# A graph kernel on one core: one stage stores two tables per pair instead of three, and another stage forms the sum of rows that was the third

## The chip, the cores and the metric

One Trainium2 chip, one of its cores. The metric is the device time of one execution in microseconds (us); 50,000 nodes and 25,000 edges are given. The kernel before takes 4420.27 us, the median of three runs from 4418.27 to 4423.72.

## The reference, cut to what matters

```
h = relu(layernorm(x));  x = x + L0(h, edges)        # graph convolution, tanh of normalised rows
h = relu(layernorm(x));  x = x + L1(h, edges)        # two relational attention layers, each ends in relu
h = relu(layernorm(x));  x = x + L2(h, edges)        # edge interaction
h = relu(layernorm(x));  x = x + L3(h, edges)        # attention over neighbours, below
L3: n = layernorm(h) * ln_g + ln_b
    out1, out2 = attention over edges and a loop of each node, with W1 and W2
    result = h + elu(concat(out1 + b1, out2 + b2)) @ Wu + bu
```

The layer norm has an epsilon of 1e-5 and runs over the 128 features. L3 itself adds its input `h`, so the output of a node is x + h + elu(...) @ Wu + bu.

Most nodes are no edge's target. Such a node takes nothing from L1's edges but relu(bias), and nothing at all from L2. For it the rows are simple: x1 is x after L0, z = x1 + relu(b1), hh = relu(layernorm(z)), n = layernorm(hh), and its output is z + hh + elu(n ... ) @ Wu + bu. The kernel computes these rows densely for all nodes and overwrites the rows of nodes that have edges at its end.

## The kernel before

The program is a line of stages, each with a barrier behind it. Two of them matter here.

**The woven stage** (`layer0_edges`, L1014, tiles named `e_`) runs from about 628 to 1355 us. It weaves two kinds of work: 50 edge blocks of 512 edges (L0's sums over edges), and 49 pairs of node tiles, a pair being 1024 nodes as a tile of 128 partitions by 8 rows by 128 features, with two members (halves) of four rows each. One turn holds one stage of each of four edge blocks (`edges(0)` to `edges(4)`, the lag in turns behind the load) and of three or four pairs (`pair(0)` to `pair(3)`). The order inside a turn is written out by hand for each engine. Turns 6 to 45 are a loop that is unrolled four times; the rest is written out.

For a pair the stage loads x1 (`e_xin<-tab`), DVE adds relu(b1) to give z (`e_z`, L1141), takes its statistics (`e_stz`, `e_mvz`), ACT makes 1/sqrt(var) (`e_rz`, L577 and L578), DVE makes minus mean times that (`e_nm`, L1168), ACT makes hh (`e_hh`, L1201). In the next turn's terms, DVE takes the statistics of hh (`e_sth`, `e_mvh`), ACT makes `e_rh`, and DVE normalises both members into n (`e_n`, L584 through `normalise`). POOL adds z and hh (`e_zh`, L1098). SP's queue stores hh, z + hh and n in three tables in HBM: `hr`, `zh_s` and `nr` (L1064).

For an edge block POOL gathers source and target rows (`e_zs`, `e_zd`), PE turns them (`e_pS`), DVE scans (`e_agg`, L1127), PE adds in `e_pY`, ACT makes tanh by three passes (`e_et`, L1220 to L1223), DVE makes x1 of the block (`e_x`, L1162) and its statistics (`e_sx`, `e_mx`), ACT `e_rx`, DVE `e_yx`, PE turns that (`e_pX`), ACT takes relu (`e_hTx`), PE multiplies, and ACT copies the result (`e_pq`, L1211). ACT also squares and sums `e_pY` for the next turn (`e_junk`, L1231).

**The output stage** (`gat_rows`, L2131, tiles named `q_`) runs from about 3368 to 3864 us with the same weave. For a pair it loads n (`q_n<-nr`) and the sum z + hh (`q_base<-zh_s`, L2169). DVE adds the biases to the sum (L2216). PE turns n, DVE applies ln_g and ln_b (`q_nT`), PE multiplies with W1 and W2 (`q_pO`), ACT takes exp and relu (`q_eo`, `q_ro`), DVE joins them (`unit`, L2202), PE multiplies with Wu (`q_pU`), DVE adds that to the base (`total`, L2208), and SP stores to `out` (L2161). For 50 edge blocks POOL gathers rows of n (`q_rows`, L741) and PE and ACT make the source rows.

In both stages a semaphore is waited for in the form `x.now()` (this block's own), `x.back(k)` (the one k blocks earlier, for reuse of a buffer), `one()` and `one_back(k)` for semaphores that rise once per pair rather than once per member.

Of the kernel before, what the change touches and what calls it, by code (L numbers as in the profile page):

```python
# [1010 lines left out]
def layer0_edges(nc, g):  # L1011
# [5 lines left out]
    nd = events(g, "nb_", "z sz rz nm hh zz sh rh nn".split())  # L1017
    s_v, s_a, s_0 = g.sem("e0_v"), g.sem("e0_a"), g.sem("e0_zero")
    two_sems = lambda n: [g.sem(f"e0_{n}{k}") for k in range(2)]
    l_s, l_k, w_x, w_q, l_n, w_o, w_h, w_n = (two_sems(n) for n in ("ls", "lk", "wx", "wq", "ln", "wo", "wh", "wn"))  # L1020
    l_d = [g.sem(f"e0_ld{k}") for k in range(4)]
    with ctx:
# [23 lines left out]
        def _(sp):  # L1046

            def turn(pair, edges):
# [25 lines left out]
            for k in range(2):  # L1074
                sp.wait_ge(w_x[k], 16 * len(range(k, Line.COUNT, 2)))
                sp.wait_ge(w_q[k], 16 * len(range(k, Line.COUNT, 2)))
                for w in (w_o, w_h, w_n):
                    sp.wait_ge(w[k], 16 * len(range(k, Pair.COUNT, 2)))

        @block.gpsimd  # L1080
        def _(pool):
            braid.credit_pairs(pool, nd.zz)

            def turn(pair, edges):
                b = edges(0)
                if b:
                    s = b.slot(2)
                    wait_alone(g, pool, ed.ti, b.back(2))
                    wait_alone(g, pool, ed.cp, b.back(2))
# [12 lines left out]
            braid.written_out(turn)

        @block.vector
        def _(v):
# [6 lines left out]
            def turn(pair, edges):  # L1112
# [36 lines left out]
                if n2:
# [978 lines left out]
def gat_rows(nc, g):  # L2128
# [9 lines left out]
    with ctx:
# [14 lines left out]
        def _(sp):  # L2153

            def turn(pair, edges):
# [484 lines left out]
```

## Time and profile before

| | |
|---|---|
| time, median of three | 4420.27 us |
| the profiled execution's own time | 4440.37 us |
| its span | 4438.7 us |
| mean granted clock of TensorE | 0.821 |
| PE, PEld, DVE, ACT, POOL busy | 68%, 39%, 77%, 49%, 47% |
| DMA | 627.71 MB, 142 GB/s over the span |
| hr, zh_s, nr stored from the woven stage | 49 transfers of 512 KB each |

The busy shares are means over all stages and say little on a change in two of them. Each stage is read from its own stretch of the timeline. In timeline rows the first number is the start in us from the span's start and the second the length; a row with xN merges N instructions. What stands in brackets is how long the engine was idle before and what ended it; "issue" means that the profile shows no release.

### The profile page before, as it was taken

The page shows a single profiled execution, that of the slowest core. Times are in us where ns is not written, and L with a number is a line of the kernel's source. Part 1 is how long each engine was busy: PE and PEld are TensorE (multiplying, and loading weights), DVE is VectorE, ACT ScalarE, POOL GpSimd, SP SyncE. Part 2 cuts the span into 40 slices and gives each one's busy share as a digit, 9 for nine tenths or more (in the row PEclk, how much of TensorE's full clock was granted, in tenths as well). Part 3 has the DMA queues.
Part 4 walks back from the last instruction along what each step waited for, and adds up shares of the span by engine and source line. Part 5 has one row for each costly group of instructions (what it writes and reads, how often), then busy time and mean ns, then how long its engine had stood idle before and what let it go on. Part 6 is the DMA issues. An engine that isn't in the chain of part 4 may idle for free. (4 is left out here: it accounts for less than half of the span.)

```text
span 4438.7 us, 67467 instructions
## 1 busy us (share of the span) xinstructions
PE 3028.4 (68%) x12342; PEld 1728.7 (39%) x12342; DVE 3396.4 (77%) x9927; ACT 2153.8 (49%) x5600; POOL 2094.9 (47%) x2258
## 2 busy tenths in 40 slices
PE   5956644444445999478999224888886999706886
PEld 1255533333332444123444112555553666503443
DVE  6978858888886888675555685888884666697997
ACT  0057756776662222162222355766664666504554
POOL 0057767777774555006553002555544555203566
PEclk9967767677767999788999555989887999958998
DMA  2079967767773222174222496444444565503332
GB/s 51 2 210 285 286 207 230 230 223 228 230 225 89 64 62 61 40 229 86 60 62 47 131 245 164 116 118 122 118 120 131 196 200 194 170 0 112 113 112 87
DMA packets 621013, 627.71 MB, mean 141 GB/s; under 512 B 167332, under 2 KB 494590, under 8 KB 614468
## 3 DMA queue, kind: packets, MB, share of 16 engines
q1 hardware_dynamic: 572900, 523.78, 39.4%
q0 software_dynamic: 48000, 102.76, 9.6%
q14 instruction: 84, 0.69, 0.0%
q8 instruction: 29, 0.48, 0.0%
HBM read 333.97 MB, written 296.91 MB: 142 GB/s over the span
## 5 line engine op out<-in xcount | busy, mean ns | idle before, releaser
L1410 PE MATMUL r_pM<-r_masked,wr 128*128 128x512 f32 x1600 | 750.0, 622 | 55.2 <-DVE r_masked L1361 31.5
L1361 DVE SCALAR_TENSOR_TENSOR r_masked<-r_typ,r_hT 128x512 f32<-128x512 f32 x800 | 493.8, 689 | 241.4 <-ACT r_hT L1388 164.0
L1410 PEld LDWEIGHTS r_pM<-r_masked,wr 128*128 128x128 f32 x1600 | 308.7, 199 | 426.7 <-issue 326.1
L1252 PE MATMUL e_pY<-ident,e_agg 128*128 128x128 f32 x400 | 134.0, 438 | 370.3 <-issue 246.7
L741 POOL DMA_INDIRECT q_rows<-nr,row_x x200 | 258.0, 1290 | 209.4 <-PE q_pT L590 149.8
L2431 POOL DMA_INDIRECT out<-o_base,o_at_o x200 | 241.6, 1208 | 162.1 <-DVE o_base L2472 93.8
L741 POOL DMA_INDIRECT r_xs<-h_tab,r_at_s x200 | 216.1, 1080 | 87.7 <-issue 51.8
L741 POOL DMA_INDIRECT r_xs<-tab,r_at_s x200 | 214.1, 1071 | 89.1 <-issue 52.3
L1252 PEld LDWEIGHTS e_pY<-ident,e_agg 128*128 128x128 f32 x400 | 106.9, 327 | 382.3 <-issue 305.1
L590 PE MATMUL g_pT<-ident,g_hT 128*128 128x128 f32 x400 | 96.0, 384 | 226.5 <-ACT g_hT L1792 177.1
L1006 PE MATMUL na_pZ<-w,na_aT 128*128 128x128 f32 x784 | 159.6, 386 | 117.7 <-ACT na_aT L988 117.6
L741 POOL DMA_INDIRECT i_hs<-hr,i_at_s x200 | 194.5, 972 | 87.9 <-issue 50.4
L741 POOL DMA_INDIRECT e_zs<-xz,src_c x200 | 191.1, 955 | 70.1 <-issue 60.7
L2239 ACT ACTIVATE q_eo<-q_pO,b 128x512 f32<-128x512 f32 x196 | 134.8, 688 | 181.9 <-PE q_pO L2274 147.9
L741 POOL DMA_INDIRECT e_zd<-xz,dst_c x200 | 192.8, 964 | 53.5 <-issue 48.5
L1006 PEld LDWEIGHTS na_pZ<-w,na_aT 128*128 128x128 f32 x784 | 147.3, 289 | 131.0 <-ACT na_aT L988 113.1
L1388 ACT ACTIVATE r_hT<-r_pS 128x512 f32<-128x512 f32 x100 | 59.6, 596 | 273.8 <-PE r_pS L590 261.3
L2274 PE MATMUL q_pO<-q_nT,w 128*128 128x512 f32 x392 | 187.7, 602 | 5.2 <-issue 5.2
L590 PEld LDWEIGHTS g_pT<-ident,g_hT 128*128 128x128 f32 x400 | 61.6, 191 | 301.3 <-ACT g_hT L1792 118.3
L1098 POOL TENSOR_TENSOR e_zh<-e_z,e_hh 128x512 f32<-128x512 f32 x98 | 139.0, 1438 | 75.0 <-ACT e_hh L1201 60.8
L1903 POOL COPY i_at_s<-row_x 128x4 int32 (+1 forms) x50 | 9.4, 187 | 347.8 <-PEq L715 327.8
L2208 DVE TENSOR_TENSOR q_base<-q_pU,q_base 128x512 f32<-128x512 f32 x98 | 67.8, 692 | 132.5 <-PE q_pU L2283 121.0
(418 smaller groups left out, 9048.8 us busy)
## 6 DMA issues: line engine op xcount, KB each, us to landing
xz<-na_xz SPq DMA_DIRECT2D x49, 1040.0 KB
r_typ<-vec_s SPq DMA_DIRECT2D x100, 256.0 KB
g_al<-alpha_s SPq DMA_DIRECT2D x100, 256.0 KB, 3.9
na_xz<-in_x SPq DMA_DIRECT2D x49, 512.0 KB
tab<-na_x SPq DMA_DIRECT2D x49, 512.0 KB
e_xin<-tab SPq DMA_DIRECT2D x49, 512.0 KB
hr<-e_hh SPq DMA_DIRECT2D x49, 512.0 KB
zh_s<-e_zh SPq DMA_DIRECT2D x49, 512.0 KB
```

What stands on the lines that cost most here:

```text
L590: last = pe.transpose(ps[:, j * P:(j + 1) * P], y4[:, j, :], g.ident[:, :])
L741: pool.indirect_dma_start(dest[:, j, :], None, table, bass.IndirectOffsetOnAxis(ap=index[:, j:j + 1], axis=0), element_offset=first).then_ ...
L1006: last = pe.matmul(pZ[p.slot(2)][m][:, j * P:(j + 1) * P], aT[:, m * J + j, :], g.w0[:, :], start=True, stop=True)
L1098: pool.tensor_tensor(zh[s][:, of(m), :], z[s][:, of(m), :], hh[s][:, of(m), :], ALU.add).then_inc(nd.zz, 1)
L1252: pe.matmul(pY[s][:, cols], agg[s][:, cols], g.ident[:, :], start=True, stop=False)
L1361: v.scalar_tensor_tensor(masked[:, r, :], typ[d.slot(4)][:, :], float(r), hT[d.slot(2)][:, :], ALU.is_equal, ALU.mult).then_inc(ev.mk, 1)
L1388: a.activation(hT[b.slot(2)][:, :], pS[b.slot(2)][:, :], ACT.Relu).then_inc(ev.hT, 1)
L1410: pe.matmul(pM[s][:, :], g.wr[:, layer * R_ + r, :], masked[:, r, :], start=(r == 0), stop=(r == R_ - 1)).then_inc(ev.mm, 1)
L2208: v.tensor_tensor(rows, four(pU[m][:, :]), rows, ALU.add).then_inc(nd.fo, 1)
L2239: a.activation(eo[:, m, k, :], pO[m][:, k, :], ACT.Exp, bias=g.b12[:, k:k + 1])
L2274: last = pe.matmul(pO[m][:, k, :], g.w12[:, k * P:(k + 1) * P], nT[:, of(m), :], start=True, stop=True)
L2431: pool.indirect_dma_start(g.out, bass.IndirectOffsetOnAxis(ap=at_o[s][:, j:j + 1], axis=0), base[s][:, j, :], None, bounds_check=N - 1, oo ...
```

## The change

In the woven stage POOL's sum `e_zh` and its store to `zh_s` go, and the table with them. The first member of a pair is normalised by ACT, as identity(scale * hh + bias) with scale `e_rh` and a new small tile `nr` = -mean * rh as bias; DVE makes `nr` and still normalises the second member. ACT's four new instructions stand behind `e_junk` and ahead of `e_rz`. The stores of hh and n both wait for ACT's new part.

In the output stage the base is loaded from `tab` (x1), a second load brings hh from `hr`, POOL adds hh onto it in one instruction of 128x1024, and DVE adds both biases, b1 and bu, in the place where it added one; this now stands with the pair that is a turn older.

```diff
@@ layer0_edges, SP
-                    for table, rows, done, stored in ((g.hr, hh, nd.hh, w_h), (g.zh_s, zh, nd.zz, w_o), (g.nr, n_, nd.nn, w_n)):
-                        wait_alone(g, sp, done, p.now())
+                    wait_alone(g, sp, nd.n0, p.one())
+                    for table, rows, done, stored in ((g.hr, hh, nd.hh, w_h), (g.nr, n_, nd.nn, w_n)):
+                        wait_alone(g, sp, done, p.now() if done is nd.hh else p.one())
@@ layer0_edges, POOL
-                p = pair(2)
-                if p:
-                    s = p.slot(2)
-                    if p.k >= 2:
-                        wait_alone(g, pool, w_o[s], 16 * p.uses(2))
-                    for m in MEMBERS:
-                        wait_alone(g, pool, nd.hh, p.now(m))
-                        pool.tensor_tensor(zh[s][:, of(m), :], z[s][:, of(m), :], hh[s][:, of(m), :], ALU.add).then_inc(nd.zz, 1)
@@ layer0_edges, DVE
-                        v.wait_ge(nd.zz, n1.back(2, m))
+                        v.wait_ge(nd.hh, n1.back(2, m))
...
-                    for m in MEMBERS:
-                        normalise(v, hh[s][:, of(m), :], mvh[:, of(m), :], rh[:, of(m)], n_[s][:, of(m), :], nd.nn)
+                    v.wait_ge(nd.n0, n2.one_back(1))
+                    v.scalar_tensor_tensor(nr[:, :], mvh[:, of(0), 0], -1.0, rh[:, of(0)], ALU.mult, ALU.mult).then_inc(nd.nr, 1)
+                    normalise(v, hh[s][:, of(1), :], mvh[:, of(1), :], rh[:, of(1)], n_[s][:, of(1), :], nd.nn)
@@ layer0_edges, ACT
+                    a.wait_ge(nd.nn, n2.one_back(2))
+                    a.wait_ge(nd.n0, n2.one_back(2))
                     for m in MEMBERS:
-                        a.wait_ge(nd.zz, n2.back(2, m))
-                        a.wait_ge(nd.nn, n2.back(2, m))
...
+                if n2:
+                    s = n2.slot(2)
+                    a.wait_ge(nd.nr, n2.one())
+                    if n2.k >= 2:
+                        a.wait_ge(w_n[s], 16 * n2.uses(2))
+                    for j in range(J):
+                        last = a.activation(n_[s][:, j, :], hh[s][:, j, :], ACT.Identity, scale=rh[:, j:j + 1], bias=nr[:, j:j + 1])
+                    last.then_inc(nd.n0, 1)
                 if n1:
                     a.wait_ge(nd.sz, n1.one())
@@ gat_rows, SP
-                    sp.dma_start(base[s][:, :, :], p.rows(g.zh_s)).then_inc(l_b[s], 16)
+                    sp.dma_start(base[s][:, :, :], p.rows(g.tab)).then_inc(l_b[s], 16)
+                    wait_alone(g, sp, nd.zh, p.one_back(2))
+                    sp.dma_start(hh[p.slot(2)][:, :, :], p.rows(g.hr)).then_inc(l_h[p.slot(2)], 16)
@@ gat_rows, POOL
+                if p:
+                    rows_ = base[p.slot(4)]
+                    wait_alone(g, pool, l_b[p.slot(4)], 16 * p.uses(4) + 16)
+                    wait_alone(g, pool, l_h[p.slot(2)], 16 * p.uses(2) + 16)
+                    pool.tensor_tensor(rows_[:, :, :], rows_[:, :, :], hh[p.slot(2)][:, :, :], ALU.add).then_inc(nd.zh, 1)
@@ gat_rows, DVE
+            v.tensor_tensor(biases[:, :], g.b1_rows[:, :], g.bu_rows[:, :], ALU.add).then_inc(s_0, 1)
...
-                    s = n1.slot(4)
-                    v.wait_ge(l_b[s], 16 * n1.uses(4) + 16)
-                    v.tensor_tensor(base[s][:, :, :], base[s][:, :, :], g.bu_rows[:, :].unsqueeze(1).broadcast_to([P, 2 * J, P]), ALU.add).then_inc(nd.bb, 1)
                 if n2:
+                    s = n2.slot(4)
+                    v.wait_ge(nd.zh, n2.one())
+                    v.tensor_tensor(base[s][:, :, :], base[s][:, :, :], biases[:, :].unsqueeze(1).broadcast_to([P, 2 * J, P]), ALU.add).then_inc(nd.bb, 1)
                     total(n2, 0)
```

How the order of ACT's instructions in one turn of the woven stage stands before (from the tanh of an edge block to the statistics' root of the next):

```order
L1223 ACTIVATE e_et<-e_et,log_col 128x512
L1226 ACTIVATE by_dst<-e_zd 128x16
L1231 ACTIVATE e_junk,e_ss<-e_pY 128x128 x4
L577 ACTIVATE e_rz<-e_mvz,eps_ln 128x8
L578 ACTIVATE e_rz<-e_rz 128x8
L577 ACTIVATE e_rx<-e_mx,eps_ln 128x4
```

and in the changed kernel:

```order
L1218 ACTIVATE e_et<-e_et,log_col 128x512
L1221 ACTIVATE by_dst<-e_zd 128x16
L1226 ACTIVATE e_junk,e_ss<-e_pY 128x128 x4
L1234 ACTIVATE e_n<-e_hh,e_nr,e_rh 128x128 x4
L577 ACTIVATE e_rz<-e_mvz,eps_ln 128x8
L578 ACTIVATE e_rz<-e_rz 128x8
L577 ACTIVATE e_rx<-e_mx,eps_ln 128x4
```

Four instructions now stand between `e_junk` and `e_rz`; all behind them moves back by four places.

The order of DVE's instructions in the same turn before (from the statistics of hh to the scan of the next turn):

```order
L829 BN_AGGR e_mvh<-e_sth 128x2 x8
L584 TENSOR_SCALAR e_n<-e_hh,e_mvh,e_rh 128x128 x8
L1162 SCALAR_TENSOR_TENSOR e_x<-e_zd,e_et 128x512
L567 BN_STATS e_sx<-e_x 128x6 x4
L571 BN_AGGR e_mx<-e_sx 128x2 x4
L1168 SCALAR_TENSOR_TENSOR e_nm<-e_mvz,e_rz 128x8
L1117 TENSOR_TENSOR e_nn<-e_zd 128x4
L1120 TENSOR_TENSOR e_ssw<-e_ss,e_nn 128x4
L1127 SCALAR_TENSOR_TENSOR e_agg<-e_keep,e_agg,e_pS 128x512
```

and in the changed kernel:

```order
L829 BN_AGGR e_mvh<-e_sth 128x2 x8
L1148 SCALAR_TENSOR_TENSOR e_nr<-e_mvh,e_rh 128x4
L584 TENSOR_SCALAR e_n<-e_hh,e_mvh,e_rh 128x128 x4
L1156 SCALAR_TENSOR_TENSOR e_x<-e_zd,e_et 128x512
L567 BN_STATS e_sx<-e_x 128x6 x4
L571 BN_AGGR e_mx<-e_sx 128x2 x4
L1162 SCALAR_TENSOR_TENSOR e_nm<-e_mvz,e_rz 128x8
L1110 TENSOR_TENSOR e_nn<-e_zd 128x4
L1113 TENSOR_TENSOR e_ssw<-e_ss,e_nn 128x4
L1120 SCALAR_TENSOR_TENSOR e_agg<-e_keep,e_agg,e_pS 128x512
```

One small instruction is added and four of the eight `e_n` are gone; `e_nm` still stands ahead of `e_nn`, `e_ssw` and the scan.

## Rows read from the trace of the kernel before

**Rows 1.** Busy time by stretch: PE, PEld, DVE, ACT, POOL, clock, DMA, GB/s.

```profile
1000.00:1100.00 100.00, 42.69 (x189) 32.89 (x188) 88.19 (x426) 69.32 (x238) 74.32 (x72) 0.74 0.72 233
3600.00:3700.00 100.00, 100.00 (x570) 67.63 (x569) 68.57 (x75) 63.56 (x108) 55.89 (x42) 1.00 0.60 201
```

**Rows 2.** Timeline of ACT in one turn of the woven stage.

```profile
1024.87 3.18 ACT L1201 ACTIVATE e_hh<-e_z,e_nm,e_rz 128x128 f32<-128x128 f32 x8
...
1031.29 0.59 ACT L1211 ACTIVATE e_pq<-e_pX 8x512 f32<-8x512 f32 x1 [1.11 <-PE e_pX L1260]
...
1032.90 0.21 ACT L578 ACTIVATE e_rh<-e_rh 128x8 f32<-128x8 f32 x1
...
1034.84 0.72 ACT L1223 ACTIVATE e_et<-e_et,log_col 128x512 f32<-128x512 f32 x1
...
1036.32 0.28 ACT L1231 ACTIVATE e_junk<-e_pY 128x128 f32<-128x128 f32 x1
...
1036.91 0.21 ACT L578 ACTIVATE e_rz<-e_rz 128x8 f32<-128x8 f32 x1
1037.77 0.30 ACT L577 ACTIVATE e_rx<-e_mx,eps_ln 128x4 f32<-128x4 f32 x1 [0.64 <-issue]
```

**Rows 3.** Timeline of DVE in the same turn.

```profile
1031.89 0.64 DVE L829 BATCH_NORM_AGGREGATE e_mvh<-e_sth 128x2 f32<-128x6 f32 x8 [0.16 <-DVE e_sth L825]
1033.15 2.14 DVE L584 TENSOR_SCALAR e_n<-e_hh,e_mvh,e_rh 128x128 f32<-128x128 f32 x8 [0.61 <-ACT e_rh L578]
1035.59 0.69 DVE L1162 SCALAR_TENSOR_TENSOR e_x<-e_zd,e_et 128x512 f32<-128x512 f32 x1 [0.30 <-issue]
...
1037.35 0.38 DVE L571 BATCH_NORM_AGGREGATE e_mx<-e_sx 128x2 f32<-128x6 f32 x4 [0.16 <-issue]
1037.65 0.14 DVE L1168 SCALAR_TENSOR_TENSOR e_nm<-e_mvz,e_rz 128x8 f32<-128x8 f32 x1
...
1038.20 1.28 DVE L1127 TENSOR_TENSOR_SCAN e_agg<-e_keep,e_agg,e_pS 128x512 f32<-128x512 uint8 x1
```

**Rows 4.** Timeline of POOL, woven stage: an undisturbed sum and one that met DVE.

```profile
1027.73 2.50 POOL L1098 TENSOR_TENSOR e_zh<-e_z,e_hh 128x512 f32<-128x512 f32 x2 [1.64 <-ACT e_hh L1201]
...
1268.34 3.22 POOL L1098 TENSOR_TENSOR e_zh<-e_z,e_hh 128x512 f32<-128x512 f32 x2 [0.63 <-issue]
```

**Rows 5.** Timeline of DVE beside it, undisturbed and meeting POOL.

```profile
1026.45 1.28 DVE L1141 TENSOR_TENSOR e_z<-e_xin,b_rows 128x512 f32<-128x512 f32 x2
...
1268.08 2.36 DVE L1141 TENSOR_TENSOR e_z<-e_xin,b_rows 128x512 f32<-128x512 f32 x2
```

**Rows 6.** Timeline of DVE in one turn of the output stage.

```profile
3597.86 0.69 DVE L2208 TENSOR_TENSOR q_base<-q_pU,q_base 128x512 f32<-128x512 f32 x1 [2.13 <-PE q_pU L2283]
3598.47 1.22 DVE L2202 SCALAR_TENSOR_TENSOR q_ro<-q_eo,q_ro 128x1024 f32<-128x1024 f32 x1
...
3600.74 1.22 DVE L2216 TENSOR_TENSOR q_base<-q_base,bu_rows 128x1024 f32<-128x1024 f32 x1
...
3602.94 1.22 DVE L2202 SCALAR_TENSOR_TENSOR q_ro<-q_eo,q_ro 128x1024 f32<-128x1024 f32 x1
...
3607.34 0.69 DVE L2208 TENSOR_TENSOR q_base<-q_pU,q_base 128x512 f32<-128x512 f32 x1 [2.13 <-PE q_pU L2283]
```

**Rows 7.** Timeline of POOL in the same turn.

```profile
3601.22 1.56 POOL L741 DMA_INDIRECT q_rows<-nr,row_x  x1 [3.21 <-PE q_pT L590]
3603.09 1.89 POOL L741 DMA_INDIRECT q_rows<-nr,row_x  x1 [0.30 <-issue]
3605.28 0.95 POOL L741 DMA_INDIRECT q_rows<-nr,row_x  x1 [0.30 <-issue]
```

**Rows 8.** Timeline of PE in the same turn: first product with Wu.

```profile
3600.25 0.39 PE L2282 MATMUL q_pU<-wu,q_ro 128*128 128x128 f32 x2
```

**Rows 9.** Busy time by stretch: while the transfers of a turn run, and after.

```profile
3598.50:3604.50 6.00, 6.00 (x36) 4.17 (x35) 5.06 (x7) 3.64 (x6) 2.97 (x2) 1.00 0.84 281
3604.50:3608.00 3.50, 3.50 (x21) 2.28 (x20) 1.37 (x3) 2.32 (x5) 2.37 (x3) 1.00 0.17 49
```

More of the change, by code:

```diff
@@ L1016, in layer0_edges @@
     ed = events(g, "e0_", "cp ti sc yy ss ssw ri q r2 x1 sx rx yx tx hx pq pe".split())
-    nd = events(g, "nb_", "z sz rz nm hh zz sh rh nn".split())
+    nd = events(g, "nb_", "z sz rz nm hh sh rh nr n0 nn".split())
     s_v, s_a, s_0 = g.sem("e0_v"), g.sem("e0_a"), g.sem("e0_zero")
     two_sems = lambda n: [g.sem(f"e0_{n}{k}") for k in range(2)]
-    l_s, l_k, w_x, w_q, l_n, w_o, w_h, w_n = (two_sems(n) for n in ("ls", "lk", "wx", "wq", "ln", "wo", "wh", "wn"))
+    l_s, l_k, w_x, w_q, l_n, w_h, w_n = (two_sems(n) for n in ("ls", "lk", "wx", "wq", "ln", "wh", "wn"))
     l_d = [g.sem(f"e0_ld{k}") for k in range(4)]
@@ L1031, in layer0_edges @@
         norm = [t[:, :, INFO_AT] for t in zd]
-        xin, z, zh = (some(n, 2, [P, 2 * J, P]) for n in ("xin", "z", "zh"))
+        xin, z = (some(n, 2, [P, 2 * J, P]) for n in ("xin", "z"))
         hh, n_ = some("hh", 2, [P, 2 * J, P]), some("n", 2, [P, 2 * J, P])
@@ L1037, in layer0_edges @@
         rz, nm, rh = (sb(n, [P, 2 * J]) for n in ("rz", "nm", "rh"))
+        nr = sb("nr", [P, J])
         bank = lambda n: ctx.enter_context(nc.psum_tensor("e0_" + n, [P, HW], F32))
@@ L1076, in _ @@
                 sp.wait_ge(w_q[k], 16 * len(range(k, Line.COUNT, 2)))
-                for w in (w_o, w_h, w_n):
+                for w in (w_h, w_n):
                     sp.wait_ge(w[k], 16 * len(range(k, Pair.COUNT, 2)))
@@ L1081, in _ @@
         def _(pool):
-            braid.credit_pairs(pool, nd.zz)
             def turn(pair, edges):
@@ L1105, in _ @@
         def _(v):
-            braid.credit(v, ed.sc, ed.ssw, ed.q, ed.x1, ed.sx, ed.yx, nd.sz, nd.nm, nd.sh)
-            braid.credit_pairs(v, nd.z, nd.nn)
+            braid.credit(v, ed.sc, ed.ssw, ed.q, ed.x1, ed.sx, ed.yx, nd.sz, nd.nm, nd.sh, nd.nr, nd.nn)
+            braid.credit_pairs(v, nd.z)
             v.memset(agg[1][:, HW - 1:HW], 0.0).then_inc(s_0, 1)
@@ L1146, in turn @@
                     v.wait_ge(nd.hh, n2.now())
-                    v.wait_ge(nd.nn, n2.back(1))
+                    v.wait_ge(nd.nn, n2.one_back(1))
                     pair_stats(v, c, g, lambda j: hh[n2.slot(2)][:, j, :], sth, mvh, nd.sh)
@@ L1174, in _ @@
             c = Chain(a, s_a, 6 * braid.unroll)
-            braid.credit(a, ed.cp, ed.ss, ed.ri, ed.r2, ed.rx, ed.hx, ed.pe, nd.rz, nd.rh)
+            braid.credit(a, ed.cp, ed.ss, ed.ri, ed.r2, ed.rx, ed.hx, ed.pe, nd.rz, nd.rh, nd.n0)
             braid.credit_pairs(a, nd.hh)
@@ L1213, in turn @@
                     a.wait_ge(nd.sh, n2.one())
-                    a.wait_ge(nd.nn, n2.back(1))
+                    a.wait_ge(nd.nn, n2.one_back(1))
+                    a.wait_ge(nd.n0, n2.one_back(1))
                     rstd(a, g, c, mvh, rh, nd.rh)
@@ L2133, in gat_rows @@
     ed = events(g, "q_", "ts ms at ae".split())
-    nd = events(g, "qn_", "tn nT o eo u ou bb fo".split())
+    nd = events(g, "qn_", "tn nT o eo u ou zh bb fo".split())
     l_s, l_b = ([g.sem(f"q_{n}{k}") for k in range(4)] for n in ("ls", "lb"))
-    w_a, l_n = ([g.sem(f"q_{n}{k}") for k in range(2)] for n in ("wa", "ln"))
+    w_a, l_n, l_h = ([g.sem(f"q_{n}{k}") for k in range(2)] for n in ("wa", "ln", "lh"))
+    s_0 = g.sem("q_zero")
     w_o = [g.sem(f"q_wo{k}") for k in range(4)]
@@ L2141, in gat_rows @@
         rows, att = some("rows", 4, [P, J, P]), some("att", 2, [NH, HW])
-        n_, base = some("n", 2, [P, 2 * J, P]), some("base", 4, [P, 2 * J, P])
+        n_, hh, base = some("n", 2, [P, 2 * J, P]), some("hh", 2, [P, 2 * J, P]), some("base", 4, [P, 2 * J, P])
+        biases = sb("biases", [P, P])
         nT = sb("nT", [P, 2 * J, P])
@@ L2181, in _ @@
         def _(pool):
+            braid.credit(pool, nd.zh)
             def turn(pair, edges):
-                b = edges(0)
+                b, p = edges(0), pair(1)
                 if b:
@@ L2193, in _ @@
             braid.credit_pairs(v, nd.nT, nd.u, nd.fo)
+            v.tensor_tensor(biases[:, :], g.b1_rows[:, :], g.bu_rows[:, :], ALU.add).then_inc(s_0, 1)
+            v.wait_ge(s_0, 1)
             def features(p, m):
@@ L2563, in shared @@
             ("info_s", [NPAD, 4], F32), ("w1big_s", [P, P], F32), ("w2big_s", [2 * P, P], F32),
-            ("xz", [N, XZ], F32), ("tab", [TABROWS, D], F32), ("hr", [TABROWS, D], F32), ("nr", [TABROWS, D], F32), ("zh_s", [N, D], F32), ("h_tab", [HROWS, D], F32),
+            ("xz", [N, XZ], F32), ("tab", [TABROWS, D], F32), ("hr", [TABROWS, D], F32), ("nr", [TABROWS, D], F32), ("h_tab", [HROWS, D], F32),
             ("pq_s", [R_, EP], F32), ("kq_s", [EP], F32), ("alpha_s", [EP], F32),
```

## The prediction

> **What bounds the kernel now.** I read the busy time by stretch first, then one turn of each of the two stages as a timeline. In the woven stage DVE is busy 88 us of 100, ACT 69, POOL 74 [rows 1]: DVE is the fullest, yet has 12% left, so the question is which wait ends last. In the output stage PE is busy 100 of 100 at a granted clock of 1.00 (the level of 2.4 GHz): nothing there can gain, it can only be held up.
>
> The woven turn lasts about 14.2 us and goes in a ring over ACT and DVE. DVE ends the statistics of hh at 1032.53, ACT's root `e_rh` ends at 1033.11, ACT's three passes of `e_et` end at 1035.56, and DVE's `e_x` starts at 1035.59, 0.03 behind [rows 2, 3]. It is `e_et` that releases `e_x`: the gap is 0.03 to 0.04 in all 48 turns of the weave that I read. `e_n`, which starts when `e_rh` is there, lies beside `e_et`: it ends at 1035.29 [rows 3]. Then `e_x`, its statistics (`e_mx` ends 1037.73), `e_nm` at 1037.65, two small ones, the scan at 1038.20, and the next ring. ACT's `e_rz`, which `e_nm` needs, ended at 1037.12, 0.53 early (0.50 to 0.54 in 47 of the 48 turns). A second chain runs from the scan over PE and ACT's `e_pq`, which ended at 1031.88, 0.65 before the statistics of hh; in one turn of four the two tie.
>
> **The change in the woven stage.** Off DVE go four `e_n`, 2.14/8 = 0.27 us each, 1.07 a turn; `nr` adds about what `e_nm` takes, 0.14 [rows 3]. I count the 0.93 as nothing: it makes DVE free at about 1034.4 instead of 1035.3, and `e_x` waits for `e_et` until 1035.56 all the same.
>
> On ACT come four activations between `e_junk` and `e_rz`. They have the form of `e_hh`: 128x128, SBUF to SBUF, scale and bias by partition; eight of these take 3.18 us, so 0.40 each and 1.59 for four [rows 2]. Nothing holds them: `nr` is there from 1033.3, they come up at 1036.57 behind `e_junk`. So `e_rz` ends at 1037.12 + 1.59 = 1038.71 and `e_nm` starts 0.04 later, at 1038.75 instead of 1037.65: 1.10 us late. Behind `e_nm` on DVE stand `e_nn`, `e_ssw`, the scan and with it both chains of the next turn; none has slack there. ACT's own `e_rx` starts at 1038.75 instead of 1037.77 and its `e_hh` about 1.1 later; both move with the scan, ahead of which nothing needs them, so neither adds. The loss is 1.10 a turn. It occurs where a pair's `n` and the next pair's `e_rz` share a turn, 48 times: **+52.8 us**. Bounds: if a part of the 0.93 could be used it would be 0.17 x 48 = 8; if all four activations were exposed and the PE chain lost 0.3 more in a quarter of the turns, 1.59 x 48 + 4 = 80. I take 53, since all three gaps are the same in every turn.
>
> POOL's sum goes, 2.50 us when undisturbed [rows 4]. It waits for `e_hh`, and of what follows it on POOL only the gathers are waited for, whose rows PE and ACT find landed turn after turn once the stage has started. I count nothing. What it takes with it is the clash with DVE's `e_z`: two of those take 1.28 us undisturbed and once 2.36 [rows 5], mostly POOL is the one held up. About -1 us in all. The store to `zh_s` is a third of the pair's stores on a queue at 0.72 of its time [rows 1] and holds up nothing. SP now waits for ACT's part before it stores hh: at about 1038.2, some 2 us behind `e_x`, against buffers that are needed 10 us later. Nothing.
>
> **The change in the output stage.** SP issues one more 512 KB load a turn, and POOL adds 128x1024 elements: twice 2.50/2 = 1.25, so 2.50 us [rows 4]. Off DVE nothing goes.
>
> What rows 4 and 5 show counts here: when DVE was within `e_z` (two inputs in SBUF) and POOL's sum began at 1268.34, DVE's pair grew by 1.08, POOL's by 0.72. Each waits for the other's instruction. The Trainium skill says the same in "SBUF — State Buffer", section "Who interferes with whom": a DVE instruction with two SBUF inputs and a GpSimd one that reads SBUF exclude each other for whole instructions. By that rule DVE's `unit` (two SBUF tiles, 1.22 us, twice a turn) and its bias addition can be held for up to 2.50 us; the trace agrees. So it matters when POOL's addition falls.
>
> Let f be the end of `total` of the second member, 3598.55 [rows 6]. SP then issues the store, the load of n and the base. The transfers move 281 GB/s from 3598.5 to 3604.5 and then 49 [rows 9], so they are through at f + 6.0. Another 0.52 MB at 281 GB/s takes 1.9: hh has landed at f + 7.9, and POOL starts at L = 8.0, ends at f + 10.5. The `unit` of the next turn wants to start at f + 9.4 (3607.94). It is held 1.1 us and ends at f + 11.7. PE's next product with Wu begins 0.56 behind the end of `unit` now (3598.47 + 1.22 to 3600.25) [rows 6, 8], with some 0.15 needed, so 0.4 is cover and the rest a stall. A longer turn moves `unit` back against POOL, so the stall halves: over two turns the ring is L + 2.50 + 1.22 + 0.15 + (3608.03 - 3600.25 = 7.78) = 19.65, a turn of 9.83 instead of 9.48 (two turns of f: 3598.55 to 3608.03). That is 0.35 x 48 = **+17 us**. Bounds: L below 7.3 leaves the turn at 9.48, 0; an L of 9.4, just before `unit`, gives 10.5, +50. Below nothing is excluded by PE's full stretch. I take 17, from the measured rate.
>
> DVE's bias addition keeps its place and length; the one bias sum at the start is 0.2 us.
>
> **Sum.** 53 + 17 - 1 = +69 us on the profiled execution's 4440.4 gives 4509. That execution is 20 us above the median; nothing in the difference belongs to either stage more than to others, so the median goes from 4420.3 to **4489**.
>
> **Rivals.** *The output stage absorbs the addition*: the load lands sooner, since its bytes meet a queue used 0.60 only [rows 1]. Then 4420 + 52 = 4472. Against it stands the rate of 281 GB/s over all of the burst.
>
> *POOL becomes the bound of the output stage.* Its gathers take 0.95 + 0.30 each undisturbed, 5.0 for four, but one that starts while DVE adds or joins SBUF tiles ends 0.82 behind that instruction's end: 3601.22 + 1.56 against 3601.96, and 3603.09 + 1.89 against 3604.16 [rows 6, 7]. Now two are so lengthened, by 0.61 and 0.94; with the addition that is 5.0 + 1.55 + 2.5 + 0.1 = 9.2, under 9.48. If all three such DVE instructions meet a gather, it is 5.0 + 2.8 + 2.5 + 0.1 = 10.4: +0.95 x 48 = 46, 4420 + 52 + 46 = 4518. The same section of the Trainium skill infers that such DVE instructions don't hold up descriptor generation; the gathers would then take 5.0 and POOL 7.6, and this case could not arise. The trace speaks against that inference, with 1.56 and 1.89.
>
> *The other side: DVE's work is what sets the woven turn.* It is busy 88% [rows 1], and if `e_x` were held by `e_n` rather than by `e_et`, 0.93 us would come off each turn and ACT's four would fall into its 31% of idle time: -45, 4420 - 45 = 4375, or 4392 with the output's 17. The place is the start of `e_x`; it decides for this case if the 0.30 between the end of `e_n` and `e_x` is a fixed cost of DVE. In the few turns where `e_n` took 0.1 longer than here, `e_x` still started 0.04 behind `e_et`, so I hold it unlikely; and `e_rz` would have to be hidden as well.
>
> *The two cancel*: the ring gives 0.9 and takes 1.1. Then only the output's part is seen, about 4430 to 4440.
>
> **How the numbers follow.** Forecast 0.52, output absorbed 0.18, POOL bound 0.16, cancel 0.06, DVE's gain 0.08. A measurement tells about 0.2%, 9 us, from no change. Faster 0.07 (the gain, with a rest where the output eats it), same 0.03, slower 0.90. The range goes from below the absorbed case to above the POOL case: 4456 to 4530.
>
> **What would show it.** In the profile after: the scans of the woven stage 15.3 us apart instead of 14.2; DVE's busy share there near 76%; `e_nm` starting 0.04 behind `e_rz` with DVE idle before it, and `e_x` still 0.03 behind `e_et`; four ACT `e_n` in 1.6 us. In the output stage: PE no longer at 100%, a turn of 9.8, one `unit` in two with a length well over 1.22, POOL's addition starting about 8 us behind the end of `total`. Wrong would be: scans 13 us apart (the DVE rival), a turn of 9.48 (absorbed), or POOL without idle time and PE waiting for `q_rows` or the base (the POOL rival).

## The result, and the profile after

The changed kernel takes **4484.08 us** (median of four executions, 4481.34 to 4487.56) against 4419.27 of the kernel before, now also of four: a ratio of 1.0143, 95% interval [1.0126, 1.0159]. Forecast were 4489 us, slower. The profiled execution took 4484.51 us, its span is 4482.7.

A stage's length is counted from the first instruction on its first tile to that of the next stage; a turn is the mean distance of the woven stage's scans 4 to 44, or of every second `total` in the output stage. "Before again" is a second profile of the kernel before.

| | before | before again | after |
|---|---|---|---|
| span | 4438.7 | 4424.8 | 4482.7 |
| woven stage / its turn | 746.3 / 14.23 | 749.5 / 14.37 | 787.9 / 15.28 |
| relations | 1359.8 | 1360.2 | 1355.4 |
| interaction | 632.8 | 631.9 | 622.6 |
| output stage / its turn | 497.5 / 9.476 | 481.7 / 9.476 | 514.5 / 10.056 |
| first `total` after the output stage's start | 33.8 | 18.4 | 22.5 |

The code of relations and interaction is the same in all kernels here, yet their lengths differ by 10 us and more between profiles. The profile of before also lost 15 us at the start of its output stage, which its second profile did not: its turn was 9.476 in both. So lengths of the output stage are compared with 481.7. After minus before again is then +38.4 in the woven stage, +32.8 in the output stage, -4.8 and -9.3 in the untouched two.

Busy time by window; columns: window, its length, busy us of PE, PEld, DVE, ACT and POOL, the granted clock, DMA share, GB/s. After:

```profile
1000.00:1100.00 100.00, 42.45 (x182) 31.95 (x182) 76.48 (x383) 72.69 (x240) 56.59 (x54) 0.70 0.57 177
3600.00:3700.00 100.00, 96.31 (x540) 64.47 (x540) 72.48 (x70) 59.60 (x100) 84.11 (x51) 1.00 0.69 238
```

Against [rows 1], DVE fell from 88 to 76 in the woven stage, though it gave away only 0.93 us of a turn: it waits more. In the output stage PE is no longer busy for 100 of 100, POOL rose from 56 to 84.

One woven turn on ACT (start, length, what; in brackets an idle time and what ended it):

```profile
1009.17 0.72 ACT L1218 ACTIVATE e_et<-e_et,log_col 128x512 f32<-128x512 f32 x1
1010.81 0.21 ACT L1226 ACTIVATION_READ_ACCUMULATOR e_junk<-e_pY 128x1 f32 x1
1010.90 1.65 ACT L1234 ACTIVATE e_n<-e_hh,e_nr,e_rh 128x128 f32<-128x128 f32 x4
1012.44 0.30 ACT L577 ACTIVATE e_rz<-e_mvz,eps_ln 128x8 f32<-128x8 f32 x1
1012.77 0.21 ACT L578 ACTIVATE e_rz<-e_rz 128x8 f32<-128x8 f32 x1
```

and on DVE:

```profile
1007.55 1.11 DVE L584 TENSOR_SCALAR e_n<-e_hh,e_mvh,e_rh 128x128 f32<-128x128 f32 x4
1009.92 0.69 DVE L1156 SCALAR_TENSOR_TENSOR e_x<-e_zd,e_et 128x512 f32<-128x512 f32 x1 [1.26 <-ACT e_et L1218]
1011.68 0.38 DVE L571 BATCH_NORM_AGGREGATE e_mx<-e_sx 128x2 f32<-128x6 f32 x4 [0.16 <-DVE e_sx L567]
1013.01 0.17 DVE L1162 SCALAR_TENSOR_TENSOR e_nm<-e_mvz,e_rz 128x8 f32<-128x8 f32 x1 [0.95 <-ACT e_rz L578]
1014.23 1.28 DVE L1120 TENSOR_TENSOR_SCAN e_agg<-e_keep,e_agg,e_pS 128x512 f32<-128x512 uint8 x1 [0.17 <-issue]
```

`e_x` starts 0.03 behind `e_et`, as in [rows 2, 3]: the 0.93 us saved on DVE have become idle time before it (1.26). `e_nm` starts 0.03 behind the end of `e_rz` (1012.98) with 0.95 of idle time before it. From the start of `e_x` to that of `e_nm` it was 2.06 us, and is now 3.09.

The output stage on DVE, two turns:

```profile
3644.97 0.69 DVE L2224 TENSOR_TENSOR q_base<-q_pU,q_base 128x512 f32<-128x512 f32 x1 [2.13 <-PE q_pU L2299]
3645.57 1.72 DVE L2218 SCALAR_TENSOR_TENSOR q_ro<-q_eo,q_ro 128x1024 f32<-128x1024 f32 x1
3654.53 0.69 DVE L2224 TENSOR_TENSOR q_base<-q_pU,q_base 128x512 f32<-128x512 f32 x1 [2.13 <-PE q_pU L2299]
3655.14 2.70 DVE L2218 SCALAR_TENSOR_TENSOR q_ro<-q_eo,q_ro 128x1024 f32<-128x1024 f32 x1
3665.15 0.69 DVE L2224 TENSOR_TENSOR q_base<-q_pU,q_base 128x512 f32<-128x512 f32 x1 [2.13 <-PE q_pU L2299]
```

on POOL (L741 are the gathers, L2201 is the new addition):

```profile
3646.36 1.77 POOL L741 DMA_INDIRECT q_rows<-nr,row_x  x1
3648.43 1.53 POOL L741 DMA_INDIRECT q_rows<-nr,row_x  x1 [0.30 <-issue]
3650.27 1.80 POOL L741 DMA_INDIRECT q_rows<-nr,row_x  x1 [0.30 <-issue]
3652.38 0.95 POOL L741 DMA_INDIRECT q_rows<-nr,row_x  x1 [0.30 <-issue]
3654.40 2.36 POOL L2201 TENSOR_TENSOR q_base<-q_base,q_hh 128x1024 f32<-128x1024 f32 x1 [1.07 <-DMA q_hh<-hr]
...
```

The addition waits 1.07 us for hh and starts 8.74 behind the end of `total` (3645.66). `unit` comes up at 3655.14, within it, and ends at 3657.84: 1.08 behind the end of the addition, about its full length. PE waits for that:

```profile
3657.97 0.48 PE L2298 MATMUL q_pU<-wu,q_ro 128*128 128x128 f32 x2 [0.88 <-DVE q_ro L2218]
```

The turns mostly alternate, 9.56 and 10.62 here. The page's groups say the same of the whole stage (busy, mean ns of one, idle time before and its releaser): `unit` has a mean of 1715 ns, and PE waited 21.6 us for it. In the other turn of two the addition finds hh landed, since the turn before was long.

```profile
L2298 PE MATMUL q_pU<-wu,q_ro 128*128 128x128 f32 x784 | 160.2, 286 | 22.0 <-DVE q_ro L2218 21.6
L2218 DVE SCALAR_TENSOR_TENSOR q_ro<-q_eo,q_ro 128x1024 f32<-128x1024 f32 x98 | 168.1, 1715 | 0.8 <-ACT q_ro L2256 0.8
```

### The profile page after: what moved, and what is told of

It reads as the page before. It is cut to its first block and busy times, and to the rows that moved or that the text cites. A ratio compares the mean times of both kernels' runs of the same rounds, so it can differ in the third digit from the quotient of the medians.

```text
span 4482.7 us, 67440 instructions
## 1 busy us (share of the span) xinstructions
PE 3023.5 (67%) x12342; PEld 1717.5 (38%) x12342; DVE 3386.0 (76%) x9781; ACT 2226.4 (50%) x5796; POOL 2136.7 (48%) x2209
## 5 line engine op out<-in xcount | busy, mean ns | idle before, releaser
L741 POOL DMA_INDIRECT e_zs<-xz,src_c x200 | 219.4, 1097 | 265.8 <-ACT by_src L1185 203.7
L741 POOL DMA_INDIRECT q_rows<-nr,row_x x200 | 295.9, 1479 | 64.5 <-issue 47.4
L741 POOL DMA_INDIRECT r_xs<-h_tab,r_at_s x200 | 214.9, 1074 | 88.0 <-issue 48.1
L741 POOL DMA_INDIRECT r_xs<-tab,r_at_s x200 | 213.7, 1069 | 87.8 <-issue 47.4
L741 POOL DMA_INDIRECT i_hs<-hr,i_at_s x200 | 191.6, 958 | 87.9 <-issue 47.1
L741 POOL DMA_INDIRECT e_zd<-xz,dst_c x200 | 194.5, 973 | 60.9 <-issue 55.2
L2298 PE MATMUL q_pU<-wu,q_ro 128*128 128x128 f32 x784 | 160.2, 286 | 22.0 <-DVE q_ro L2218 21.6
L2218 DVE SCALAR_TENSOR_TENSOR q_ro<-q_eo,q_ro 128x1024 f32<-128x1024 f32 x98 | 168.1, 1715 | 0.8 <-ACT q_ro L2256 0.8
```

The source lines that it names most:

```text
L741: pool.indirect_dma_start(dest[:, j, :], None, table, bass.IndirectOffsetOnAxis(ap=index[:, j:j + 1], axis=0), element_offset=first).then_ ...
L2218: v.scalar_tensor_tensor(ro[:, m, :, :], eo[:, m, :, :], 1.0, ro[:, m, :, :], ALU.min, ALU.add).then_inc(nd.u, 1)
L2298: pe.matmul(o, ro[:, m, 0, cols], g.wu[:, 0, :], start=True, stop=False)
```

## Experiments

Each ratio is to executions of the kernel before that were taken beside that kernel; their medians lay between 4417.59 and 4425.45.

| kernel | median us | ratio to before | woven stage / turn | output stage / turn |
|---|---|---|---|---|
| ACT's half alone | 4464.27 | 1.0092 [1.0065, 1.0120] | 791.0 / 15.27 | 481.9 / 9.476 |
| sum moved alone | 4441.40 | 1.0043 [1.0027, 1.0059] | 739.1 / 14.24 | 514.4 / 10.106 |
| after, ACT's `e_n` behind `e_rz` | 4429.08 | 1.0020 [1.0005, 1.0035] | 736.2 / 14.18 | 516.3 / 10.124 |
| addition, no load | 4469.48, one run | | 788.3 / 15.27 | 485.1 / 9.485 |
| load, no addition | 4456.01, one run | | 788.8 / 15.27 | 484.1 / 9.476 |
| after, hh loaded first | 4466.65 | 1.0100 [1.0083, 1.0116] | 787.9 / 15.28 | 489.1 / 9.536 |
| before, `e_et` early | 4393.64, one run | | 727.7 / 13.91 | 481.7 / 9.476 |
| before, `e_et` and `e_x` early | 4369.77 | 0.9905 [0.9873, 0.9937] | 692.9 / 13.10 | 481.6 / 9.476 |
| the same and ACT's half | 4367.39 | 0.9892 [0.9867, 0.9918] | 695.4 / 13.29 | 483.4 / 9.476 |
| the whole change, reordered | 4354.40 | 0.9856 [0.9836, 0.9876] | 676.1 / 13.04 | 488.6 / 9.531 |

**The kernel before, once more.**

> The kernel before, once more, for its profile. If the 11.6 us that its output stage lost before its first store, and the 5 us in the first two turns of the woven stage, belong to the kernel, they stand here again; if they are chance they don't. The span then is 4438 or nearer 4418.

4426.49 us; its lengths are in the first table. The loss at the start of the output stage is gone, so it was chance. The slow start of the woven stage stands again: its scans 0 to 3 took 44.6 us in the first profile and 43.9 in this one.

**ACT's half alone, and the sum alone.** The two parts of the change apart:

```
 # half alone: z + hh still made and stored in the woven stage
+    last = a.activation(n_[s][:, j, :], hh[s][:, j, :], ACT.Identity, scale=rh..., bias=nr...)   # 4, ahead of e_rz
-    for m in MEMBERS: normalise(...)          # DVE
+    normalise(... of(1) ...)
 # sum alone: DVE still normalises both members; the output stage is that of the changed kernel
-    pool.tensor_tensor(zh[s]..., z[s]..., hh[s]..., ALU.add)
```

> The kernel before with only the woven stage's half for ACT: POOL's sum, its table and the output stage stay. Theory 1 (four ACT instructions ahead of e_rz hold e_nm): scans 15.2 us apart instead of 14.2, +1.03 x 48 = +49, about 4469; output turn 9.48. Rival A (the woven loss comes from the removed store or from POOL's freed time): scans 14.2 apart, 4420. Rival B (DVE's relief counts where POOL's sum still ties the turn): faster, about 4375.

> The kernel before with only the sum moved: no e_zh and no zh_s, base and hh loaded and added by POOL in the output stage; DVE normalises both members. Theory 1: scans 14.2 us apart; output turn 10.0 as in the changed kernel, +0.56 x 48 = +27, less what a smoother start of the stages gives (5 and 12 us in one profile): between 4430 and 4447. Rival A: the scans alone lengthen to 15.2, and the total is as changed, 4484.

Both times came out within 5 us of what was expected and the turns within 0.1. The half has all of the woven loss (15.27) and none of the output's; the sum has all of the output's (10.106) and none of the woven. 0.92% and 0.43% make 1.35%, both together 1.43%: within the intervals they add up.

**Place or work.** Is it four more instructions on ACT, or that they stand ahead of `e_rz`?

```
 if n1: rstd(a, g, c, mvz, rz, nd.rz)
+if n2: ... a.activation(n_[s]...) ...      # was ahead of e_rz
```

> The changed kernel with ACT's four normalising instructions put behind e_rz instead of ahead of it. Theory 1: e_nm starts as early as before; e_rx, e_ri and e_hh are 1.0 to 1.1 later but have that slack (e_rx would end 0.1 ahead of its use), so scans 14.2 to 14.4 apart and 49 us less than the changed kernel: about 4437. Rival (it is ACT's fuller turn that counts, not the place): scans stay 15.2 apart, 4484.

The woven turn is 14.18: no loss is left, with ACT busy 80 of 100. On ACT and then DVE of this kernel:

```profile
1001.22 0.21 ACT L578 ACTIVATE e_rz<-e_rz 128x8 f32<-128x8 f32 x1
1001.34 1.63 ACT L1238 ACTIVATE e_n<-e_hh,e_nr,e_rh 128x128 f32<-128x128 f32 x4
```

```profile
1001.65 0.38 DVE L571 BATCH_NORM_AGGREGATE e_mx<-e_sx 128x2 f32<-128x6 f32 x4 [0.16 <-DVE e_sx L567]
1001.95 0.14 DVE L1162 SCALAR_TENSOR_TENSOR e_nm<-e_mvz,e_rz 128x8 f32<-128x8 f32 x1
```

`e_rz` ends at 1001.43, ahead of `e_mx`, and `e_nm` follows without idle time. The whole loss of the woven stage was the place.

**Addition and load apart**, in the output stage of the changed kernel; in both kernels hh is missing from the output:

```
 # addition, no load
-sp.dma_start(hh[p.slot(2)]..., p.rows(g.hr))
-pool.tensor_tensor(rows_, rows_, hh[...], ALU.add)
+pool.tensor_tensor(rows_, rows_, rows_, ALU.add)
 # load, no addition
-pool.tensor_tensor(rows_, rows_, hh[...], ALU.add).then_inc(nd.zh, 1)
+pool.sem_inc(nd.zh, 1)
```

> The changed kernel without the second load of the output stage: POOL adds the base to itself, so hh is missing from the output. If the late landing of hh sets the turn (8.7 us behind the end of total in the changed kernel), the addition now starts some 1.9 us earlier, ahead of unit, and the turn falls to about 9.5. If POOL's own work sets it (four gathers of 6.1 us together, their gaps, 2.36 for the addition: 9.55 from one addition to the next), the turn stays between 9.5 and 9.6 with no POOL idle; if it is the shared read path alone, wherever the addition falls, the turn stays 10.1.

> The changed kernel with the second load but without POOL's addition (hh is missing from the output). If the loss of the output stage comes from POOL's instruction holding DVE's unit or from POOL's fullness, the turn is 9.48 as before the change; if 512 KB more a turn on the queue costs by itself, it stays above 9.48.

Each alone costs nothing in the turn: 9.485 and 9.476. With the addition alone, and then with the load alone:

```profile
3600.00:3700.00 100.00, 99.98 (x572) 67.83 (x569) 68.82 (x75) 63.06 (x107) 82.69 (x53) 1.00 0.60 202
```

```profile
3600.00:3700.00 100.00, 100.00 (x568) 67.59 (x567) 66.80 (x74) 62.37 (x105) 58.12 (x43) 1.00 0.73 250
```

The first adds a tile to itself in 1.90 us instead of 2.36, so it is a little lighter than the real one. The next kernel needs no such reserve.

**The same addition, with hh there in time.** The load is issued at the head of SP's turn, ahead of the store:

```
+if p: wait nd.zh; sp.dma_start(hh[p.slot(2)]..., p.rows(g.hr))
 wait nd.fo; sp.dma_start(p.rows(g.out), base...)
 sp.dma_start(n_...); sp.dma_start(base[s]..., p.rows(g.tab))
-wait nd.zh; sp.dma_start(hh[p.slot(2)]..., p.rows(g.hr))
```

> The changed kernel with one move: in the output stage SP issues the load of hh at the head of its turn, ahead of the store of the finished pair, instead of behind the loads of n and the base. It is then issued some 7 us earlier and has landed before POOL has done its gathers. If the loss in the output stage needs the late landing (POOL's addition beginning 8.7 us behind the end of total and holding unit), the output turn falls from 10.06 to below 9.6 and the stage from 514 to 482-487 us; the kernel then takes about 4455-4465. The base rows are still loaded behind the store, so POOL's addition can start no earlier than about 6.5 us behind the end of total. If it is rather POOL's fullness (four gathers of which three are lengthened, and the addition, 9.55 without idle time), the turn stays at 10.0 or more and the kernel at about 4480. The woven stage is untouched: 15.28.

The turn is 9.536, as expected; the stage (489.1) and the median lie 2 us above what was expected. Of the 32.8 us lost, 25.4 are back, and 17.4 of the median. So load and addition together cost little once hh is there in time. POOL is now full; it has no idle time but the gaps of 0.16 and 0.30 (the `unit` at 3606.02 took 1.66, and PE is still busy for 100 of 100):

```profile
3604.23 2.36 POOL L2203 TENSOR_TENSOR q_base<-q_base,q_hh 128x1024 f32<-128x1024 f32 x1
3606.75 1.77 POOL L741 DMA_INDIRECT q_rows<-nr,row_x  x1 [0.16 <-issue]
3608.82 1.53 POOL L741 DMA_INDIRECT q_rows<-nr,row_x  x1 [0.31 <-issue]
3610.66 1.81 POOL L741 DMA_INDIRECT q_rows<-nr,row_x  x1 [0.30 <-issue]
3612.77 0.95 POOL L741 DMA_INDIRECT q_rows<-nr,row_x  x1 [0.30 <-issue]
3613.74 2.36 POOL L2203 TENSOR_TENSOR q_base<-q_base,q_hh 128x1024 f32<-128x1024 f32 x1
```

From addition to addition it is 9.51 here. The mean turn is 0.06 above the 9.476 of before, 3 us over the stage, and the first `total` comes 4.2 us later than in the kernel before. That POOL sets these 0.06 is read from the rows and was not tried.

**Is the woven ring the one that was read?** If `e_x` waits for `e_et`, both can go earlier in the kernel before:

```
 # ACT
-e_hTx, e_pq, e_rh, e_et, e_junk, e_rz, e_rx
+e_et, e_hTx, e_pq, e_rh, e_junk, e_rz, e_rx
 # DVE (not in the first of the three)
-e_sth, e_n, e_x, e_sx, e_nm
+e_sth, e_x, e_sx, e_n, e_nm
```

> The kernel before with ACT's e_et ahead of the transposed h alone; DVE's order stays, so e_x is still behind both members of e_n. If e_x then simply waits for e_n, whose end was 0.30 us ahead of the start of e_x, the woven turn gains at most 0.30: 13.9-14.2, and the kernel takes 4405-4420. If e_et was the bound and e_n's end moves too, as e_n follows e_rh, the gain is the same 0.3. A gain of 1 us would say that e_n plays no part.

> The kernel before with the same new order of e_et and e_x, but DVE normalises both halves and ACT none. Theory 1: DVE's 12.5 us and its fixed gaps set the turn, 13.3 to 13.5, about 4380: here the half would be worth its 0.9 us. Rival (PE chain): no gain, 4420.

> The kernel before with the half for ACT, and the ring taken apart: ACT makes e_et right behind e_hh instead of behind e_rh, DVE makes e_x and its statistics right behind those of hh and normalises after them, ACT's half stands behind e_rz. Theory 1 (the ring over e_rh, e_et, e_x sets the turn): e_x no longer waits, and DVE's 11.6 us of work or POOL's 12.8 become the bound: scans 12.6 to 13.0 apart, -1.3 x 48, about 4350 to 4360. Rival (DVE's fullness was the bound all along and the ring only looked so): 14.2 less 0.93, 13.3, about 4375. Rival (ACT's two relu and copy steps for PE come 1 us later and the PE chain takes the place): no gain, 4420.

With `e_et` alone the turn falls by 0.32, just the 0.30 by which `e_n` ended ahead of `e_x` [rows 3]; its single time of 4393.64 is below what was expected. The turn accounts for 15 us, and the interaction stage, whose code is the same, was 10 us shorter in that profile than in before again. With `e_x` ahead of `e_n` as well the turn is 13.10, below the 13.3 to 13.5 that were expected, and the kernel 1% faster than before. So the ring over `e_et` and `e_x` did hold the turn. DVE is then busy 94 of 100, with next to no idle time between `e_mvh` and the scan:

```profile
1003.30 0.64 DVE L829 BATCH_NORM_AGGREGATE e_mvh<-e_sth 128x2 f32<-128x6 f32 x8 [0.16 <-DVE e_sth L825]
1003.86 0.66 DVE L1155 SCALAR_TENSOR_TENSOR e_x<-e_zd,e_et 128x512 f32<-128x512 f32 x1
1005.88 2.11 DVE L584 TENSOR_SCALAR e_n<-e_hh,e_mvh,e_rh 128x128 f32<-128x128 f32 x8
1007.90 0.16 DVE L1168 SCALAR_TENSOR_TENSOR e_nm<-e_mvz,e_rz 128x8 f32<-128x8 f32 x1
1008.48 1.28 DVE L1127 TENSOR_TENSOR_SCAN e_agg<-e_keep,e_agg,e_pS 128x512 f32<-128x512 uint8 x1
```

Here 0.93 us off DVE should have counted, and it did not: with ACT's half the turn is 13.29, where 12.6 to 13.0 were expected, and DVE's share falls to 88. The 13.29 is the number of the rival by which DVE's fullness had been the bound all along, but only by luck, since the same order without the half has 13.10. PE's waits for gathered rows, without and then with the half, from 900 to 1100 us (engine, what, releaser: us in total, times, longest):

```profile
PE e_pY L1252 <- DMA e_zd<-xz,dst_c: 87.8, 14, 7.2
```

```profile
PE e_pY L1265 <- DMA e_zd<-xz,dst_c: 66.3, 13, 6.7
```

In both kernels PE waits for gathered rows in the scan's chain, and in both POOL, which gathers them, is full. One turn of POOL with the half, cut to its ends; the seven gathers left out have 0.30 or 0.31 ahead of each:

```profile
1012.59 2.50 POOL L1100 TENSOR_TENSOR e_zh<-e_z,e_hh 128x512 f32<-128x512 f32 x2
1015.25 1.48 POOL L741 DMA_INDIRECT e_zd<-xz,dst_c  x1 [0.16 <-issue]
...
1026.45 1.28 POOL L1100 TENSOR_TENSOR e_zh<-e_z,e_hh 128x512 f32<-128x512 f32 x1
```

From scan 4 to scan 44 POOL's idle time beyond these short gaps is 1.50 and 1.04 us a turn in the two profiles of before, 0.09 with `e_et` and `e_x` early, and 0.00 with the half as well. So the new order fills POOL along with DVE, and taking work off DVE alone leaves POOL's turn as it is; the gathers even take 1.06 on average instead of 0.98. That asks for the other part of the change, which frees POOL.

**The whole change in that order.** It has ACT's `e_n` behind `e_rz`, `e_et` and `e_x` early, no sum in the woven stage, and hh loaded first in the output stage.

> The change as a whole (no stored sum, ACT normalises one half, the sum made in the output stage) with three moves: ACT's four e_n behind e_rz, e_et ahead of the transposed h and e_x ahead of e_n on DVE (as in the early kernels), and hh loaded at the head of SP's turn in the output stage. Against the kernel with the early order and the half, only POOL's sum leaves the woven stage. If POOL's sum delayed the gathers there (PE waited for their rows), the woven turn falls from 13.29 to 12.5-12.9; if the ring over e_rh, e_et and e_x or the delayed e_rx sets it, it stays at 13.1-13.3. With an output turn of 9.5 the kernel takes about 4335-4365; with one of 10.06, 30 us more.

4354.40 us (4348.87 to 4364.63), the fastest of all: 1.4% under the kernel before, 2.9% under the changed one. The woven stage loses 19 us against the half with POOL's sum, and the rows of `e_zd` are no longer waited for. The turn, 13.04, lies between the two expectations, so neither is borne out as put. Against the same order without any of the change (13.10) it has hardly moved; what the woven stage gains there, 17 us, lies mostly in its first and last turns. What ended the waits from 900 to 1100 us now:

```profile
PE e_pY L1255 <- DVE e_agg L1120: 59.2, 15, 4.8
PE e_pX L1263 <- ACT e_hTx L1208: 32.9, 15, 2.8
ACT e_pq L1213 <- PE e_pX L1263: 27.5, 16, 2.0
```

ACT waits 27.5 us for PE's product with `e_hTx`, which now stands behind `e_et`; behind `e_pq` stand `e_rh`, `e_rz` and DVE's `e_nm`. The product itself has become longer. With `e_et` and `e_x` early alone, and then with the whole change:

```profile
1002.99 1.02 PE L1260 MATMUL e_pX<-e_hTx,wq 128*8 128x512 f32 x2 [0.69 <-ACT e_hTx L1214]
```

```profile
1004.23 1.79 PE L1263 MATMUL e_pX<-e_hTx,wq 128*8 128x512 f32 x2 [2.63 <-ACT e_hTx L1208]
```

The granted clock over these rows is 1.00 (the level of 2.4 GHz) in the first and 0.53 in the second, nearly the level of 1.2 GHz; PE was idle for 0.69 us before the first and for 2.63 before the second. The product takes over 1.5 us in 26 of the 39 turns read of the whole change, in 9 with the half alone, and in none with the early order alone. ACT's time from the end of `e_hTx` to `e_pq` rises by it from 1.18 to 1.69 us on average. That this chain sets the turn is read from the rows and was not tried.

## Why the prediction was right, and where it was off

- **0.93 us off DVE count nothing**: right. `e_x` starts 0.03 behind `e_et`, and the time went into idle time.
- **ACT's four make `e_nm` 1.10 late**: right. It is 1.03 between `e_x` and `e_nm`. In the turn it is 1.04 against the first profile of before, 0.91 against the second, and 1.10 between the changed kernel and the one with `e_n` behind `e_rz`. The four take 1.54 from start to start instead of 1.59. The term was +52.8 us; ACT's half alone shows +44.7 and +41.5 in the stage, against the two profiles of before. 48 turns of 1.04 would be 50: the first and last turns do not pay in full.
- **The second chain**: read too kindly. The prediction had `e_pq` 0.65 ahead of the statistics of hh and a tie in one turn of four. Over the stage `e_pq` ends within 0.11 of them in 22 of 48 turns and later than that in 6. The change moves both chains alike, so the forecast did not suffer from it.
- **POOL's sum, -1**: too small in the stage, 7 to 10 us (739.1 against 746.3 and 749.5), and 3 between the half alone and after. The turn is the same (14.24); most of it lies between scans 0 and 3, which take 38.6 instead of 44.6 and 43.9. Why POOL's sum costs something at the start was not settled.
- **The output stage, +17**: this term was mis-sized. It is +32.8, 0.58 a turn instead of 0.35. The mechanism is the one described: hh lands, POOL adds, `unit` is held, PE waits. In rows of after the ring over two turns is 8.74 + 2.36 + 1.08 + 0.13 + 7.87 (3657.97 to 3665.84) = 20.18, against 19.65 in the prediction. The addition, 2.36 instead of 2.50, and `unit`, 1.08 instead of 1.22, were even shorter. What was wrong is L, the start of the addition: 8.74 instead of 8.0. The failed step is "so they are through at f + 6.0", and not the rate. In [rows 9] the stretch ends 5.95 behind f with the transfers still running, and a load counts as landed only when the last of its 16 completions has come. The base is issued 1.58 behind f, and in before again it takes 5.2 us from issue to landing (median of the page, last number):

```profile
q_base<-zh_s SPq DMA_DIRECT2D x49, 512.0 KB, 5.2
```

  So it lands at f + 6.7 and not at 6.0. In after the medians of 34 turns are f + 6.84 for the base and f + 8.49 for hh: hh comes 1.65 behind the base, less than the 1.9 of the prediction. In the turn shown the last completion of hh is at 3654.23, and POOL starts 0.17 later. The queue keeps its rate to the end (after, columns as above; f is 3645.66):

```profile
3650.70:3651.70 1.00, 1.00 (x6) 0.46 (x5) 0.67 (x2) 0.54 (x1) 1.00 (x1) 1.00 1.02 385
3651.70:3652.70 1.00, 1.00 (x4) 0.26 (x3) 0.70 (x1) 1.00 (x3) 0.70 (x2) 1.00 0.98 397
3652.70:3653.70 1.00, 1.00 (x11) 1.00 (x11) 0.00 (x0) 1.00 (x3) 0.63 (x1) 1.00 0.53 187
```

  The ring holds two turns, so 20.18 is 10.09 a turn. The stage's mean is 10.056, 0.58 above before: +28 of the 32.8 us. Another 4 lie before the first `total` (22.5 against 18.4), for which the prediction had no term; the addition alone and the load alone show 20.5 and 20.8 there. What delays it was not settled.
- **The rule of the Trainium skill** ("SBUF — State Buffer", section "Who interferes with whom"), by which a DVE instruction with two inputs in SBUF and a GpSimd one that reads SBUF exclude each other: the trace agrees. In after, 46 times a `unit` began within the addition, and it ended 1.08 or 1.09 behind the addition's end, at lengths from 1.65 to 3.32. Its inference that such DVE instructions leave descriptor generation alone: the trace disagrees. In the kernel before, the 90 of 200 gathers that began within `unit` or the bias addition ended 0.81 to 0.83 behind the end of that instruction; the 110 others took 0.94 to 0.96. In after three of four gathers in a turn meet one and take 1.53 to 1.80.
- **The rivals.** The output stage absorbs the addition: false at 10.06. POOL as the bound, at 10.4: not here, but POOL is close. I had two lengthened gathers in the sum and 9.2; there are three, as this rival had it, but they are lengthened by 2.3 in all and not by 2.8, and POOL's turn is 9.51 where hh is early. (The rival's own sum has a slip: 10.4 is 0.92 above 9.48, so 44 us and not 46.) DVE as the bound, 13 us: false here. Once `e_et` and `e_x` are early DVE has next to no idle time, but neither has POOL, and no kernel here shows a turn that DVE's relief shortened.
- **The sum.** 53 + 17 - 1 = 69 was forecast, 64.8 is the difference of the medians. By stages it is 38 to 42 and 33, or 71 to 75, of which the medians show 65; the untouched stages differ by more than that between profiles. So the two woven terms, 52 together, were 10 to 14 too large and the output's 16 too small. That the total was only 4 off is in part luck: the errors cancelled. The direction and both mechanisms were not luck.

## What to carry to other kernels

Before moving work to a less busy engine, read which instructions of that engine are waited for and put the new ones behind them: the same four activations cost 1.04 us a turn ahead of `e_rz` and nothing behind it. Time off the busiest engine is worth nothing where that engine's waits end by another engine's work, or where a second engine is as full: 0.93 us a turn off DVE gave nothing in the old order, which waited for `e_et`, nor in the new one, where POOL was full. The order alone (`e_et` and `e_x` early) gave 1%; on top of it the whole change, which also frees POOL, gave about another 0.5%. Which part of it brings that is not separated, since POOL's sum was not moved in the new order without ACT's half. A load that an addition waits for goes ahead of the store that waits for the end of the turn. And when a transfer's landing is forecast, count from issue to landing and not to where the byte rate falls: here that was 0.7 us, most of what the forecast missed in the output stage's turn.

## What the runs showed of the hardware that was not expected

- A POOL addition of 128x1024 takes 2.36 us from two tiles and 1.90 from one tile read twice.
- POOL's gathers took 0.95 us undisturbed, and 1.53 to 1.96 when they began within a DVE instruction with two inputs in SBUF: in the output stage of after their mean is 1.48 (295.9 us for 200). So a turn of POOL that would be 4 x 1.25 + 2.36 = 7.4 us takes 9.51 (with hh loaded first).
- The load without the addition moves 250 GB/s, where the two profiles of before have 201 [rows 1] and 191, and the turn stays at 9.476.
- PE's product of `e_hTx` took 1.02 us at a granted clock of 1.00 and 1.79 at 0.53, behind an idle time of PE of 2.63 us instead of 0.69.
